# Ties of four tiles counted on ScalarE in the second attention step, the first flag one tile sooner, and three edits of order at the first norm, the queries and the last norm

## What was changed

Five edits. (1) At the start VectorE takes the first norm's mean and variance ahead of the weight's scaling, and ScalarE takes the root ahead of its copy of the weight. (2) GpSimd waits for two projected tiles in place of 11 before it copies the first queries. (3) In `A1` the flag's sum stands behind tile 4 of the chain in place of tile 5. (4) In `A1`'s long branch VectorE marks 7 tiles; ScalarE marks and counts the last 4, each by two instructions: `Abs` of (entry minus limit) times 2^60 and `Relu` of 1 minus that, with a sum. VectorE hands it the limit by an extra `set_limit` and waits for the count on `tie_mark`. (5) The last norm is taken in two groups, tiles 0 to 7 and 8 to 10, and its steps on VectorE stand between the last tiles' `read_a`.

```diff
-            split_w("L0", WH[:, :, 0:2 * D], raw[:, :, 0:2 * D])
             for loaded in ld_x:
                 act.wait_ge(loaded, 16)
-            root("L0")
+            act.wait_ge(var_ready, NORM["L0"])
+            act.activation(std[:, :], var[:, :], ACT.Sqrt).then_inc(std_ready, 1)
+            split_w("L0", WH[:, :, 0:2 * D], raw[:, :, 0:2 * D])
+            act.wait_ge(norm_ready, NORM["L0"])
...
-                pool.wait_ge(proj_read, PJ[name] + NT)
-                pool.wait_ge(proj_hi, PJ[name] + NT)
+                pool.wait_ge(proj_read, PJ[name] + 2)
+                pool.wait_ge(proj_hi, PJ[name] + 2)
...
-                        if t == T_FIRST + 3:
+                        if t == T_FIRST + 2:
                             pe.wait_ge(t_done, t + 1)
                             raised(name, 0)
...
             act.wait_ge(limit_ready, 2)
+            for k, t in enumerate(range(TIES_DVE["A1"], NT)):
+                if k:
+                    act.wait_ge(tie_mark, 2 * k)
+                act.activation(tie_row[1], E[:, t, :], ACT.Abs, bias=lifted[:, t:t + 1],
+                               scale=LIFT).then_inc(tie_mark, 1)
+                act.wait_ge(tie_mark, 2 * k + 1)
+                act.activation(EQ[:, t, :], tie_row[1], ACT.Relu, bias=1.0, scale=-1.0,
+                               accum_out=ties[:, t:t + 1]).then_inc(tie_mark, 1)
+            act.wait_ge(tie_mark, 2 * (NT - TIES_DVE["A1"]))
+            act.wait_ge(limit_ready, 3)
             pipeline(act, (0, diff_row("A1")), (1, strip_of_turned("A1")))
...
-            each_tile(act, last)
+            for g, (t0, t1) in enumerate(END):
+                act.wait_ge(var_ready, NORM["end"] + g)
+                act.activation(std[:, t0:t1], var[:, t0:t1], ACT.Sqrt).then_inc(std_ready, 1)
+                act.wait_ge(norm_ready, NORM["end"] + g)
+                for t in range(t0, t1):
+                    last(t)
...
-                    for t in range(NT):
+                    own = TIES_DVE[name]
+                    if own < NT:
+                        set_limit()
+                    for t in range(own):
                         dve.tensor_scalar(EQ[:, t, :], E[:, t, :], upper[:, t:t + 1], 0.0, ALU.is_equal, ALU.add,
                                           accum_out=ties[:, t:t + 1]).then_inc(m, 1)
-                    dve.wait_ge(m, m4 + NT)
+                    dve.wait_ge(m, m4 + own)
+                    if own < NT:
+                        dve.wait_ge(tie_mark, 2 * (NT - own))
...
+                def finish_rows(t, b):
+
+                    if t == NT - 4:
+                        dve.wait_ge(ld_late, 32)
+                        dve.wait_ge(x_beta, 1)
+                        end_norm(0)
+                    elif t == NT - 3:
+                        times_gamma(0)
+                        plus_x(0, 3)
+                        times_gamma(1)
+                    elif t == NT - 2:
+                        end_norm(1)
+                        plus_x(1, 4)
+                        times_gamma(2)
+                        plus_x(2, 7)
+
+                ends = [(3, finish_rows)] if name == "A1" else []
...
-                    pipeline(dve, (0, keep_untied), (2, read(GA[name], read_a)), peel=NT)
+                    pipeline(dve, (0, keep_untied), (2, read(GA[name], read_a)), *ends, peel=NT)
```

More of the change, by code:

```diff
@@ L34 @@
 LIFT = 2.0 ** 60
+TIES_DVE = {"A0": NT, "A1": NT - 4}
 T_FIRST = 2
@@ L239, in build @@
         second_look = {name: sem(f"second_look_{name}") for name in KEEP}
-        limit_ready, row_diff = sem("limit_ready"), sem("row_diff")
+        limit_ready, row_diff, tie_mark = sem("limit_ready"), sem("row_diff"), sem("tie_mark")
+        end_step = sem("end_step")
         pads = sem("pads")
@@ L1102, in _ @@
             then(ins)
+            norm_open()
             dve.wait_ge(ld_small, 16 * 2)
@@ L1543, in read_a, with end_norm, times_gamma, plus_x @@
                     return stat(t, Y)
+                def end_norm(g):
+                    t0, t1 = END[g]
+                    dve.wait_ge(gather_read, GA["A1"] + t1)
+                    for t in range(t0, t1):
+                        ins = dve.bn_aggr(mv[:, t, :], stats[:, t, :])
+                    ins.then_inc(end_step, 1)
+                    dve.wait_ge(end_step, 4 * g + 1)
+                    dve.tensor_scalar(var[:, t0:t1], mv[:, t0:t1, 1], LN_EPS, None, ALU.add).then_inc(var_ready, 1)
+                    dve.wait_ge(std_ready, NORM["end"] + g)
+                    dve.reciprocal(rstd[:, t0:t1], std[:, t0:t1]).then_inc(end_step, 1)
+                    dve.wait_ge(end_step, 4 * g + 2)
+                    dve.scalar_tensor_tensor(out=nmr[:, t0:t1], in0=mv[:, t0:t1, 0], scalar=-1.0, in1=rstd[:, t0:t1],
+                                             op0=ALU.mult, op1=ALU.mult).then_inc(norm_ready, 1)
+                def times_gamma(k):
+                    t0, t1 = PIECES[k]
+                    dve.wait_ge(fin_a, t1)
+                    dve.tensor_tensor(Y[:, t0:t1, :], Y[:, t0:t1, :],
+                                      gam[:, :].rearrange("p (a d) -> p a d", a=1).broadcast_to([P, t1 - t0, D]),
+                                      ALU.mult).then_inc(end_step, 1)
+                def plus_x(k, made):
+                    t0, t1 = PIECES[k]
+                    dve.wait_ge(end_step, made)
+                    dve.tensor_tensor(Y[:, t0:t1, :], Y[:, t0:t1, :], X[:, t0:t1, :], ALU.add).then_inc(fin, 1)
+                def finish_rows(t, b):
[13 more added lines that the diff above has]
+                ends = [(3, finish_rows)] if name == "A1" else []
                 def keep_untied(t, b):
@@ L1549, in keep_untied @@
                                              op0=ALU.is_ge, op1=ALU.mult, accum_out=one(zkept, t)).then_inc(kept, 1)
-                def set_limit():
-                    dve.tensor_scalar(lifted, upper, -LIFT, None, ALU.mult).then_inc(limit_ready, 1)
                 with dve.If(unsettled < 1):
                     set_limit()
+                    if name == "A1":
+                        dve.wait_ge(tie_mark, 2 * (NT - TIES_DVE[name]))
+                        set_limit()
                     mark(flag_ready)
@@ L1559, in _ @@
                     dve.wait_ge(t_done, T_FIRST)
-                    pipeline(dve, (0, keep_e), (2, read(GA[name], read_a)), peel=NT)
+                    pipeline(dve, (0, keep_e), (2, read(GA[name], read_a)), *ends, peel=NT)
                 with dve.If(unsettled >= 1):
@@ L1578, in _ @@
                     project_rows(PJ["L3a"], evac_l3a)
-            norm_stats("end")
-            dve.wait_ge(ld_late, 32)
-            dve.wait_ge(x_beta, 1)
-            for t0, t1 in PIECES:
-                dve.wait_ge(fin_a, t1)
-                then(dve.tensor_tensor(Y[:, t0:t1, :], Y[:, t0:t1, :],
-                                       gam[:, :].rearrange("p (a d) -> p a d", a=1).broadcast_to([P, t1 - t0, D]),
-                                       ALU.mult))
-                dve.tensor_tensor(Y[:, t0:t1, :], Y[:, t0:t1, :], X[:, t0:t1, :], ALU.add).then_inc(fin, 1)
 _ORDER = ["x", "adjT", "L0_gnn_weight", "L0_gnn_learnable_diag_1", "L0_gnn_bias", "L1_gnn_W_sa", "L1_gnn_a_sa",
```

20 lines of the change are left out of this document (12 added, 8 removed).

## The program it belongs to

```python
h = jnp.maximum(_layernorm(x, axis=-1), 0.0)
x = x + _L0_gnn_ref(h, adj, weight, learnable_diag_1, bias)   # (h - (adj @ h) * (d + 1)) @ W + b
h = jnp.maximum(_layernorm(x, axis=-1), 0.0)
x = x + _L1_gnn_ref(h, adj, adj, ...)                         # gated sum of two neighbour sums
h = jnp.maximum(_layernorm(x, axis=-1), 0.0)
x = x + _L2_gnn_ref(h, adj, W_stack)                          # two attention layers, masked by adj
h = jnp.maximum(_layernorm(x, axis=-1), 0.0)
x = x + _L3_gnn_ref(h, adj, W1, W2, W3, U1, U2, U3, gamma, beta)
```

```python
for s in range(STEPS):
    A = _adj_from_feats(Xa, W1, W2, W3)   # sort, cumulative sum < 0.9, softmax of what is kept
    Xf = Rf @ Xf; Xb = Rb @ Xb; Xa = A @ Xa
    Z = Z + (Xf @ U1[s] + Xb @ U2[s] + Xa @ U3[s])
Y = X + Z                                  # then a layer norm with gamma and beta
```

## Baseline

| | |
|---|---|
| time, median of 3 runs | 1161.16 us (1160.06 to 1163.42) |
| profiled execution, its time | 1161.47 us |
| its span, first to last instruction | 1159.6 us |
| mean granted TensorE clock | 0.915 of full speed |
| busy: PE, DVE, ACT, POOL | 80%, 65%, 44%, 3% of the span |

### Its profile

One profiled execution on the slowest core, in us unless ns is written; L12 is line 12 of the kernel. 1 busy time (PEld: TensorE's weight loads), 2 busy tenths in 40 slices (PEclk: granted clock), 3 DMA queues, 4 the chain that ended last, 5 costly groups with the idle time before them and its releaser, 6 DMA issues.

```text
span 1159.6 us, 13986 instructions
## 1 busy us (share of the span) xinstructions
PE 928.5 (80%) x4807; PEld 766.6 (66%) x4807; DVE 757.3 (65%) x1288; ACT 512.6 (44%) x886; POOL 39.0 (3%) x101
## 2 busy tenths in 40 slices
PE   3998799958999789996779598979699299713883
PEld 2787688858899788995558457867444145613773
DVE  4653455454566446775579994323589999898994
ACT  4204655345323333334668904424588971202332
POOL 0000000000100001100130000000200000000000
PEclk9998999979999889997889898999889599965997
DMA  9000000000000000001115300000211010000001
GB/s 347 23 1 1 22 1 1 1 1 1 1 0 0 19 1 1 1 0 47 51 34 142 100 0 1 0 19 8 79 48 54 23 50 1 1 0 0 1 0 48
DMA packets 42895, 32.67 MB, mean 28 GB/s; under 512 B 3218, under 2 KB 40796, under 8 KB 42844
## 3 DMA queue, kind: packets, MB, share of 16 engines
q1 hardware_dynamic: 42844, 32.02, 9.0%
HBM read 30.63 MB, written 1.39 MB: 28 GB/s over the span
## 4 chain that ended last, share of the span: by engine, by line
PE 19%; DVE 14%; issue 13%; ACT 6%; DVEq 0%; ACTq 0%; POOL 0%; POOLq 0%
PE out L808 6%; ACT u_rows_a L599 4%; PE scores L923 3%; DVE e_strip L1518 2%; PE turned_ps L941 2%; DVE small L1301 2%; DVE is_tie L1471 1%; DVE run L1402 1%; DVE e_strip L1522 1%; PE scores L837 1%; PE scores L848 1%; DVE tmp L1393 1%; PE turned_ps L848 1%; PE scores L718 1%; PE turned_ps L923 1%
## 5 line engine op out<-in xcount | busy, mean ns | idle before, releaser
L599 ACT ACTIVATE u_rows_a<-e_rows,small 128x1354 f32<-128x1354 f32 x104 | 146.6, 1411 | 19.4 <-DVE small L1340 19.4
L808 PE MATMUL out<-h_rows,adj_strip 128*128 128x256 f32 x484 | 108.8, 382 | 0.0
L779 PE MATMUL out<-feat,adj_t 128*128 128x256 f32 (+1 forms) x484 | 107.5, 380 | 1.5 <-DVE x_rows L1116 1.5
L779 PEld LDWEIGHTS out<-feat,adj_t 128*128 128x128 f32 x484 | 91.4, 189 | 15.6 <-DVE x_rows L1116 1.9
L808 PEld LDWEIGHTS out<-h_rows,adj_strip 128*128 128x128 f32 x484 | 91.3, 192 | 11.7
L923 PE MATMUL scores<-feat_fb,adj_strip 128*128 128x512 f32 x154 | 73.0, 633 | 17.0 <-ACT feat_fb L624 13.5
L1346 DVE SCALAR_TENSOR_TENSOR tmp<-e_rows,small 128x1354 f32<-128x1354 f32 x52 | 84.5, 1625 | 0.0
L708 PE MATMUL turned_ps<-ident,tmp 128*128 128x128 f32 x132 | 30.8, 332 | 55.9 <-ACT tmp L433 39.0
L923 PEld LDWEIGHTS scores<-feat_fb,adj_strip 128*128 128x128 f32 x154 | 31.3, 205 | 56.0 <-issue 38.4
L616 ACT ACTIVATE e_strip<-e_rows,small 128x1354 f32 (+1 forms) x22 | 31.3, 1421 | 74.8 <-DVE small L1553 34.0
L1346 DVE SCALAR_TENSOR_TENSOR kept_tile<-e_rows,small 128x1354 f32<-128x1354 f32 x39 | 63.4, 1626 | 0.0
(11 more groups left out here) (338 smaller groups left out, 2140.7 us busy)
## 6 DMA issues: line engine op xcount, KB each, us to landing
adj_strip<-in_adjT SPq DMA_DIRECT2D x22, 704.0 KB, 4.7
adj_t<-in_adjT SPq DMA_DIRECT2D x11, 704.0 KB, 12.6
u_weights<-in_L_gnn_U SPq DMA_DIRECT2D x8, 256.0 KB, 4.7
x_rows<-in_x SPq DMA_DIRECT2D x2, 512.0 KB, 4.1
tmp<-in_L_gnn_W_stack SPq DMA_DIRECT2D x2, 512.0 KB, 4.3
out_rows<-y_rows SPq DMA_DIRECT2D x2, 512.0 KB
tmp<-in_L_gnn_U SPq DMA_DIRECT2D x2, 256.0 KB, 3.0
x_rows<-in_x SPq DMA_DIRECT2D x1, 384.0 KB, 6.2
```

The costliest lines, as they stand in the source:

```text
L599: act.activation(out2[:, (k % 2) * N:(k % 2 + 1) * N], E[:, t, :], [ACT.Relu, ACT.Sign][k % 2], bias=nudged[:, t:t + 1], accum_out=[relu_s ...
L779: ins = pe.matmul(bank[:, 0:n], AT[:, j, cols(t)], features[:, j, 0:n], start=(j == 0), stop=(j == NT - 1))
L808: ins = pe.matmul(OUT[b][:, 0:D], ADJ[:, b, j, :], H[:, j, :], start=(j == 0), stop=(j == NT - 1))
```

## Timing with the edit

The kernel now needs 1.6% less time.

The changed kernel takes 1142.83 us (median of 4 runs, 1141.5 to 1146.13) against 1162.29 for the kernel before (median of 4 runs): ratio 0.9838, 95% interval 0.9809 to 0.9868. That is 1.6% faster, clear of no change. A later set of six runs gave 1140.16 and 0.9807 (0.9782 to 0.9832), and all eleven runs together, one more among them, have a median of 1140.73, from 1136.43 to 1146.13. The range of the forecast, 1132 to 1147, holds both medians; its middle, 1138, is 2 to 5 us too hopeful. The first median lies outside the narrower range that the forecast gave its own case (1134 to 1142) and inside that of rival 1 (1141 to 1144); the second lies in the narrower range.

What follows compares the result with a forecast made beforehand. No engine fills the span; each later stage waits for the one before. Terms 2.7 + 3.7 + 2.7 + 3.2 + 4.8 + 6.1 = 23.2 us off 1161.47 gave 1138.3, adjusted to the median 1138 us; range 1132 to 1147.

Steps and rivals of the forecast that it cites:

- rival 1: TensorE's clock gives nothing back and one or two other gaps fall: 2.7 to 6 us less, 1141 to 1144; chance 0.18.
- its own case: The forecast's main case, all terms saved as summed, 1138 us with a range from 1134 to 1142; chance 0.60.
- First norm: At the start, statistics and root ahead of the weight's work: first tile at 14.2 in place of 16.92, 2.7 us saved.
- Rival 4: The skill page's drain at the table load is real here: 1.4 us less gain, 1139.5; chance 0.05.
- Queries: Four changes from projection to scores: TensorE starts one handover after VectorE's last evacuation, 3.7 us saved in all.
- TensorE's clock behind the queries: First score tiles of two attention layers: shorter idle time may hold the clock; 2.7 us taken, bounds 0 and 5.5.
- First flag: Flag's sum behind tile 4 of TensorE's chain, at 986.2 in place of 989.44: VectorE goes on 3.2 us sooner.
- Ties: Second step's tie marking, seven tiles on VectorE and four on ScalarE: 12.3 us in place of 17.1, 4.8 saved.
- Rival 2: ScalarE is late for the ties, so VectorE waits on `tie_mark`: 4.8 us less gain, 1143; chance 0.09.
- Rival 5: ScalarE's marks aren't exact, a tie count is too small, and the general search runs: about 1640 us; chance 0.02.
- Last norm: At the end, two groups with gamma and x worked in before tile 10's read: end at 1148.5, 6.1 us saved.
- rival 3: Last norm's early part collides with tile 10's read, or a late root holds tile 9: up to 5 us less, 1143; chance 0.06.

Runs made afterwards that it cites:

- the second execution: The changed kernel run and profiled once more, with no edit: 1138.56 us; the kernel before, profiled beside it, took 1160.57.
- warm_stages: Changed kernel plus idle TensorE identity turns ahead of five projections and ahead of L2a's and L2b's first and third score tiles: 1130.19 us, ratio 0.9736.
- a third execution: The changed kernel unchanged, profiled in the set timed beside the two groups of edits; that set's median was 1140.16 us, ratio 0.9807.
- warm_both: Changed kernel plus idle TensorE identity turns before its first tile and before first and third score tiles of two attention layers: 1137.73 us, ratio 0.9792.

## Review

### Why the prediction was right, and where it wasn't

- **First norm**: right at its place, 2.80 for 2.7. How much of it reaches the end is open: the run without it says 0 to 3.1. Rival 4, a drain behind the table load that puts the root 1.4 us later, didn't come: load to root is 11.61 - 10.31 = 1.30 us, and 1.29 at the last norm. The Trainium skill (ScalarE: Activation LUTs, What ACT_TABLE_LOAD costs) gives 1380 ns of drain besides the load; here the measurement decides, and there is none behind the load.
- **Queries**: right, 3.90 for 3.7. The handover taken as 0.1 measured 0.06 in the first attention layer: TensorE starts at 283.86, and VectorE's last evacuation ends at 283.80.
- **TensorE's clock behind the queries**: this is the term that was mis-sized. At its two places it gave 2.0 for 2.7; the clock fell at both all the same, but for 3.4 us where the kernel before was low for 6.8. And the sum took the clock at those places alone, as though all other stages kept the falls that the kernel before showed. In the profiled execution 3.7 us are missing there, so that the whole term came to -1.7; in the second execution, laid beside the kernel before that was profiled with it, VectorE's tick was 7.4 us sooner and the whole term +0.7. That these 3.7 us are the clock's is argued from this difference, from the windows and from `warm_stages`; they were not followed stage by stage. The forecast of 1138 was that second execution (1138.56), and rival 1 (1141 to 1144) was the first, in its size and in its second half, other gaps that fall; its first half, a clock that gives nothing back, didn't come: not two cases with one chance each, but one kernel whose executions differ. That this one execution met 1138 to 0.6 us was in part luck.
- **First flag**: 3.16 for 3.2 against the kernel before. That it is worth more in company was not seen: the prediction let the early gains through to the flag unhindered, which holds only because this edit takes the flag's sum from behind a later tile of a chain that the clock had set back.
- **Ties**: 5.18 for 4.8. ScalarE took 2.91 a tile where 3.0 was worked out, and began 0.2 after VectorE. Rival 2 (ScalarE late) had 5.43 us of slack against it, near the 4.8 forecast. Rival 5 (the general search) didn't run.
- **Last norm**: 6.25 for 6.1, in the order forecast; VectorE fits gamma, x and gamma in ahead of tile 10 to the tenth, so rival 3 stayed away narrowly: the read at 1129.09 follows them without idle time, and tile 10's product ended at 1129.05, so the read lost nothing either.

### What to carry to other kernels

A gain ahead of stages that TensorE bounds need not be worth its length at the end: here the same early edits left VectorE's tick 5.0 or 7.4 us sooner, by the execution. Give such a gain a band, and lay two executions of each kernel side by side before a few microseconds are put down to an edit. Where an engine's clock falls in idle time ahead of a stage, look there for time first; filling such gaps ahead of five projections and the first scores with idle products brought some 10 us, nearly half as much as all five edits. And before an edit is costed alone, ask which later wait it runs into, and whether another edit of the same change removes that wait.

### What the runs showed of the hardware

Some falls of the clock stood at the same time of the span in two executions of one program (390.0 and 93.1 us) while the work around them had moved by up to 2.95 us; others moved (243.2 and 239.8 us), and a third execution fell at 388.1 and 94.6. In `warm_both` TensorE fell to 1.2 GHz at 14.66 us behind two waits of 1.29 and 0.73 us, though it had worked for 10.7 of the 12.7 us before; and in the changed kernel it held behind a gap of 2.22 us at 426.08 for the first 1.5 us of products and fell then. Why one short gap is followed by a fall and another isn't, these runs don't settle.
